# Gate/up additions moved from GpSimd to VectorE, with weight quarters converted on ScalarE and summed as bf16

### Which function is being tuned?

```python
x = x + attn(layernorm(x)) @ wo.T      # 16 heads; each row attends over its own heads
z = layernorm(x)
g = z @ ((gate_w - 128) * gate_scale[:, None]).T     # gate_w, up_w: 8192 x 2048, bytes
u = z @ ((up_w - 128) * up_scale[:, None]).T
x = x + (silu(g) * u) @ ((down_w - 128) * down_scale[:, None]).T
```

### Which lines change?

GpSimd leaves the gate/up stage but for sums of activation quarters, which are cut into pieces of 512 columns (VectorE's into pieces of 2048). ScalarE copies only products 0 and 2 and turns the four weight quarters to bf16; VectorE sums these, reads products 1 and 3 to 6 straight from PSUM, and makes the sums of h. The byte tiles are two instead of four. In the down stage the last of the four output quarters is finished by GpSimd.

```diff
-                e.tensor_tensor(wop[g % 8][:], quarter(i), quarter(k),   # VectorE, bytes
-                                ALU.subtract).then_inc(s_wv, 1)
...
+                e.tensor_tensor(ws[sn % 8][:], wq[v % 2][left][:], wq[v % 2][right][:],
+                                op).then_inc(s_wv, 1)
...
+                        if p == 1:
...
+                            e.tensor_tensor(c21g[b][:], m4[b][:], gu_bank(kb, b, 1),
+                                            ALU.add).then_inc(s_c21[b], 1)
+                        if p == 2:
...
+                            e.tensor_tensor(y[b][:], m3[b][:], gu_bank(kb, b, 1),
+                                            ALU.subtract).then_inc(s_y[b], 1)
+                        if p == 3:
+                            e.wait_ge(s_y[b], kb + 1)
+                            e.tensor_tensor(m3[b][:], m3[b][:], gu_bank(kb, b, 3),
+                                            ALU.add).then_inc(s_c12[b], 1)
+                            e.wait_ge(s_c21[b], kb + 1)
+                            e.tensor_tensor(m4[b][:], m4[b][:], gu_bank(kb, b, 3),
+                                            ALU.subtract).then_inc(s_z[b], 1)
                         if p == 4:
-                            e.wait_ge(s_y[b], kb + 1)
-                            e.tensor_tensor(m2[b][:], m2[b][:], gu_bank(kb, b, 4),
+                            e.tensor_tensor(y[b][:], y[b][:], gu_bank(kb, b, 4),
                                             ALU.add).then_inc(s_c22a[b], 1)
...
+                            e.tensor_tensor(hq(1), h21[b][:], hq(0),
+                                            ALU.add).then_inc(s_hc[b], 1)
+                            e.tensor_tensor(hq(6), h12[b][:], hq(0),
+                                            ALU.subtract).then_inc(s_hc[b], 1)
...
-                        if p >= 4:
-                            e.wait_ge(s_cp[b], 4 * kb + p - 3)
+                        if p in (4, 6):
+                            e.wait_ge(s_cp[b], 2 * kb + p // 2 - 1)
+                        elif p == 5:
+                            e.wait_ge(s_y[b], kb + 1)
                         elif kb >= 1:
...
+                            e.wait_ge((s_z, s_c11a, s_c22, s_c11)[p][b], kb)
...
+                e.activation(wq[v % 2][i][:], gu8[v % 2][:, i * 1024:(i + 1) * 1024], AF.Copy,
                              bias=-128.0).then_inc(s_wa, 1)
...
                 if q == 6:
                     e.wait_ge(s_dd, 24 * f + 16 + tt + 1)
-                    e.tensor_tensor(c12[:, sl], c12[:, sl], bank(tt), ALU.add).then_inc(s_evv, 1)
+                    e.tensor_tensor(fe[:, sl], bank(tt), dsc[:, f * 512:(f + 1) * 512],
+                                    ALU.mult).then_inc(s_evv, 1)
...
+                    e.tensor_tensor(c12[:, sl], c12[:, sl], fe[:, sl], ALU.add).then_inc(s_o11, 1)
```

More of the change, by code:

```diff
@@ L99, in unit, with sum_slot_free @@
     return 0, v % 2, (1,)
[L102 to L108, removed]
+def sum_slot_free(sn):
+    return (sn - 8) // 5, (0, 2, 4, 5, 6)[(sn - 8) % 5]
 def down_by_dve(j):
@@ L232, in build @@
         s_oa = sem("s_oa")
+        s_o11 = sem("s_o11")
+        s_os11 = sem("s_os11")
         ident = at("ident", [128, 128], BF16, P0)
@@ L273, in build @@
                 for b in range(2)]
[L274 to L282, removed]
+        gu8 = [at(f"gu8_{i}", [128, 4096], U8, (R3 + 8192, R2)[i]) for i in range(2)]
+        wq_at = ((R4 + 10240, R4 + 20480, R4 + 8192, R4 + 22528),
+                 (R2 + 4096, R2 + 6144, R2 + 8192, R2 + 10240))
+        wq = [[at(f"wq{i}{k}", [128, 1024], BF16, wq_at[i][k]) for k in range(4)]
+              for i in range(2)]
+        ws_at = (R2 + 12288, R2 + 16384, R0 + 57344, R0 + 61440)
+        ws = [at(f"ws{i}", [128, 1024], BF16, ws_at[i // 2] + 2048 * (i % 2)) for i in range(8)]
+        m4, c21g, m3, y = ([at(f"{name}_{b}", [128, 512], F32,
+                               R0 + 24576 + 4096 * i + 2048 * b) for b in range(2)]
+                           for i, name in enumerate(("m4", "c21g", "m3", "yg")))
+        sg = [[at(f"sg{b}{i}", [128, 512], F32, R0 + 40960 + 2048 * (4 * b + i))
                for i in range(4)] for b in range(2)]
@@ L318, in x2_place, with out_quarter, out_tile @@
                 "p (c s) -> p c s", c=8)[:, :, t % 4 * 128:(t % 4 + 1) * 128]
+        def out_quarter(o):
+            i = o % 32
+            return (21, i) if i < 8 else (12, i - 8) if i < 16 else ((22, 11)[i % 2], (i - 16) // 2)
         def out_place(o):
-            f, quarter, tt = o // 32, (21, 12, 22, 11)[o % 32 // 8], o % 8
+            quarter, tt = out_quarter(o)
             tile = (tt // 4) * 8 + (4 if quarter > 20 else 0) + tt % 4
-            col = (quarter % 2 == 0) * 1024 + f * 512
+            col = (quarter % 2 == 0) * 1024 + o // 32 * 512
             return slice(tile * 128, (tile + 1) * 128), slice(col, col + 512)
         def out_chunk(o):
-            return o // 32 * 56 + (16, 32, 48, 56)[o % 32 // 8] + o % 8
+            quarter, tt = out_quarter(o)
+            return o // 32 * 56 + {21: 16, 12: 32, 22: 48, 11: 48}[quarter] + tt
+        def out_tile(o):
+            quarter, tt = out_quarter(o)
+            return o // 32 * 24 + {21: 0, 12: 8, 22: 16}[quarter] + tt
         block = ctx.enter_context(nc.Block())
@@ L411, in load_gu @@
                 pair, mat, _ = unit(v)
[L412 to L416, removed]
+                if v >= 2:
+                    e.wait_ge(s_wa, 4 * (v - 1))
+                e.dma_start(out=gu8[v % 2][:], in_=gu_t[2 * pair + mat]).then_inc(
+                    s_gu[v % 2], 16)
             def store_h(b, pair, ku):
@@ L435, in load_h, with store_11 @@
                                 in_=a_sc[b].ap()[m, c]).then_inc(s_ar[j % 4], 16)
+            def store_11(f, tt):
+                rows, cols = out_place(32 * f + 17 + 2 * tt)
+                e.wait_ge(s_o11, 8 * f + tt + 1)
+                e.dma_start(out=out_rows[rows, cols],
+                            in_=c12[:, tt * 512:(tt + 1) * 512]).then_inc(s_os11, 16)
             def wait_chunk_done(j):
@@ L444, in _ @@
             load_gu(1)
[L445 to L449, removed]
+            for v in range(2, NU + 4):
                 if v < NU:
                     load_gu(v)
-                pair, mat, blocks = unit(v - 5) if v >= 5 else (0, 0, ())
+                pair, mat, blocks = unit(v - 4) if v >= 4 else (0, 0, ())
                 if mat:
                     for b in blocks:
-                        store_h(b, pair, (v - 6) // 2 - b)
-                if v == NU + 2:
+                        store_h(b, pair, (v - 5) // 2 - b)
+                if v == NU + 1:
                     e.wait_ge(s_p[0], 7 * (NU - 2))
@@ L497, in _ @@
                             s_y1b[o % 4], 16)
-                    if out_chunk(o) == j - 1:
+                    if out_chunk(o) == j - 1 and out_quarter(o)[0] != 11:
                         rows, cols = out_place(o)
                         e.wait_ge(s_oa, o + 1)
[L501 to L513, removed]
+                        e.dma_start(out=out_rows[rows, cols],
+                                    in_=ot[out_tile(o) % 4][:]).then_inc(
+                            s_os[out_tile(o) % 4], 16)
+                if 57 <= j < 65:
+                    store_11(0, j - 57)
+            rows, cols = out_place(62)
+            e.wait_ge(s_oa, 63)
+            e.dma_start(out=out_rows[rows, cols], in_=ot[47 % 4][:]).then_inc(s_os[47 % 4], 16)
+            for tt in range(8):
+                store_11(1, tt)
             for i in range(4):
-                e.wait_ge(s_os[i], 16 * 16)
+                e.wait_ge(s_os[i], 16 * 12)
+            e.wait_ge(s_os11, 16 * 16)
         @block.gpsimd
@@ new lines, in _ @@
+            piece = [slice(i * 512, (i + 1) * 512) for i in range(8)]
+            for i in piece:
+                e.tensor_tensor(x2s1[0][:, i], x2q[0][0][0][:, i], x2q[0][1][1][:, i],
+                                ALU.add).then_inc(s_xp, 1)
+            e.wait_ge(s_ymm, NQ)
+            e.wait_ge(s_tea, NT + 12)
+            e.wait_ge(s_ted, NT + 12)
+            for i in piece:
+                e.tensor_tensor(x2s5[1][:, i], x2q[1][0][0][:, i], x2q[1][0][1][:, i],
+                                ALU.add).then_inc(s_xp, 1)
@@ L580, in _ @@
+            e.wait_ge(s_tea, 2 * NT)
+            e.wait_ge(s_ted, 2 * NT)
+            for i in piece:
+                e.tensor_tensor(x2s1[1][:, i], x2q[1][0][0][:, i], x2q[1][1][1][:, i],
+                                ALU.add).then_inc(s_xp, 1)
             for f in range(2):
@@ L593, in _ @@
                                         ALU.subtract).then_inc(s_dd, 1)
+                for tt in range(8):
+                    sl = slice(tt * 512, (tt + 1) * 512)
+                    e.wait_ge(s_evv, 40 * f + 32 + tt + 1)
+                    e.wait_ge(s_oa, 32 * f + 17 + 2 * tt + 1)
+                    e.tensor_tensor(c12[:, sl], c12[:, sl], fe[:, sl], ALU.add).then_inc(s_o11, 1)
```

(140 more changed lines are left out.)

86 lines of the change are left out of this document (47 added, 39 removed).

### What does the profiler show before the change?

The page is one execution under the profiler, slowest core; times in us unless marked ns, Lnnn a source line. Parts: engine busy times, 40 slices in busy tenths (PEclk is TensorE's granted clock), DMA queues, the critical chain, the costliest instruction groups (busy, mean ns, idle before and its releaser), DMA issues.

```text
span 3597.4 us, 49168 instructions; the slowest of 8 cores (3581.2 to 3597.4 us)
## 1 busy us (share of the span) xinstructions
PE 3354.3 (93%) x16192; PEld 1542.4 (43%) x16192; DVE 1787.9 (50%) x1938; ACT 1013.4 (28%) x1862; POOL 1382.4 (38%) x951
## 2 busy tenths in 40 slices
PE   4899999999997999999999999999998899999998
PEld 2444444445553444444444444444443344444443
DVE  2300000037767766676677667666766233552255
ACT  2411111136553333233333333332333111001200
POOL 0000000000005777777777777777677101200120
PEclk9999999999998999999999999999999999999999
DMA  6555444235541234324333442343242866795565
GB/s 138 135 103 107 90 92 95 64 135 194 193 152 59 47 57 65 54 44 65 59 53 50 65 59 47 57 65 52 46 65 57 252 193 184 228 275 182 184 194 186
DMA packets 197878, 399.81 MB, mean 111 GB/s; under 512 B 45568, under 2 KB 119424, under 8 KB 191360
## 3 DMA queue, kind: packets, MB, share of 16 engines
q1 hardware_dynamic: 186112, 346.34, 39.5%
q0 software_dynamic: 9216, 33.56, 5.5%
q10 hardware_dynamic: 2304, 16.78, 1.1%
HBM read 312.74 MB, written 117.44 MB: 120 GB/s over the span
## 4 chain that ended last, share of the span: by engine, by line
PE 49%; POOL 19%; issue 15%; DVE 8%; DMA 5%; ACT 3%; DVEq 1%; ACTq 0%; POOLq 0%; SPq 0%
PE ps L1036 21%; PE ps L882 16%; PE ps L955 6%; PE ps L1008 5%; POOL m L553 4%; DMA xrow<-x_own 4%; POOL hx L578 3%; DVE wop L646 3%; POOL m L555 2%; POOL hx L576 2%; POOL hx L573 2%; POOL hx L574 2%; ACT m L1190 2%; POOL c21g L543 2%; POOL hx L577 1%
## 5 line engine op out<-in xcount | busy, mean ns | idle before, releaser
L1008 PE MATMUL ps<-x2q,wop 128*128 128x512 bf16 x4096 | 925.8, 383 | 77.7 <-ACT m L1190 76.2
L1036 PE MATMUL ps<-wdb,har 128*128 128x512 bf16 x3584 | 776.9, 380 | 14.3 <-DMA har<-a_sc 10.0
L1008 PE MATMUL ps<-x2s,wop 128*128 128x512 bf16 x3072 | 692.2, 380 | 38.3 <-DVE m L756 28.2
L1008 PEld LDWEIGHTS ps<-x2q,wop 128*128 128x128 bf16 x4096 | 402.1, 99 | 579.4 <-issue 112.9
L1036 PEld LDWEIGHTS ps<-wdb,har 128*128 128x128 bf16 x3584 | 351.0, 98 | 440.2 <-issue 19.9
L1008 PEld LDWEIGHTS ps<-x2s,wop 128*128 128x128 bf16 x3072 | 298.1, 98 | 415.1 <-issue 66.1
L882 PE MATMUL ps<-xnT,pw 128*128 128x512 bf16 x2048 | 442.2, 379 | 0.0
L1190 ACT ACTIVATE m<-ps 128x512 f32<-128x512 f32 x512 | 284.5, 598 | 546.6 <-PE ps L1008 529.6
L697 DVE TENSOR_REDUCE nmx<-ps 128x4 f32<-128x512 f32 x64 | 43.3, 677 | 584.1 <-PE ps L932 583.8
L646 DVE SCALAR_TENSOR_TENSOR wop<-gu 128x1024 bf16<-128x1024 uint8 x198 | 331.9, 1703 | 0.0
L543 POOL TENSOR_TENSOR c21g<-m,m 128x512 f32<-128x512 f32 x128 | 186.2, 1473 | 368.4 <-ACT m L1190 368.4
(11 more groups left out here) (86 smaller groups left out, 2790.6 us busy)
## 6 DMA issues: line engine op xcount, KB each, us to landing
har<-a_sc SPq DMA_DIRECT2D x224, 512.0 KB, 4.7
a_sc<-hx SPq DMA_DIRECT2D x64, 896.0 KB, 12.8
gu<-gu_t SPq DMA_DIRECT2D x66, 512.0 KB, 4.6
xrow<-x_own SPq DMA_DIRECT2D x16, 1024.0 KB
xr<-x_own SPq DMA_DIRECT2D x16, 1024.0 KB, 5.0
y_sc<-xr ACTq DMA_DIRECT2D x16, 1024.0 KB, 4.2
uq<-wd_t SPq DMA_DIRECT2D x32, 512.0 KB, 9.3
y1b<-y_sc SPq DMA_DIRECT2D x64, 256.0 KB, 6.3
```

The source lines that it names most:

```text
L1008: ins = e.matmul(gu_bank(kb, b, p), wop[g % 8][:, c * 128:(c + 1) * 128], x2[:, c * 512:(c + 1) * 512], start=(c == 0), stop=(c == 7))
L1036: ins = e.matmul(bank(tt), har[j % 4][:, (tt // 4) * 2048 + cc * 512 + (tt % 4) * 128: (tt // 4) * 2048 + cc * 512 + (tt % 4 + 1) * 128], ...
```

### What were the times without the change?

| | before |
|---|---|
| time, median of 3 runs | 3601.61 us (3598.4 to 3604.28) |
| the profiled execution: time, span | 3598.96 us, 3597.4 us |
| TensorE matmul busy | 3354.3 us (93%) |
| VectorE busy | 1787.9 us (50%) |
| GpSimd busy | 1382.4 us (38%) |
| ScalarE busy | 1013.4 us (28%) |
| chain that ended last | TensorE 49%, GpSimd 19%, issue 15%, VectorE 8% |

### Faster or slower?

Change in run time: -4.2%.

The changed kernel took 3441.89, 3451.55 and 3455.39 us where the kernel before took 3598.4, 3601.61 and 3604.28 us: a ratio of 0.9578, 95% interval 0.9545 to 0.9612, so 4.2% or some 150 us faster.

A forecast was written before the change was run, and what follows sets the result against it. TensorE was taken to set the pace without reaching it, held up by waits for PSUM banks. About 110 us from gate/up's pace, 20 from its ends and 5 from the kernel's end made 135 us: 3466 us, range 3435 to 3520.

The forecast's parts named there:

- The pace of the gate/up stage: Gate/up stage: TensorE's unit of 112 matmuls goes from 26.0 us towards the down stage's 24.1, about 110 of 125 us back.
- The reason given for it: Gate/up stage: 125 us lost waiting for PSUM banks, released by a relay from ScalarE to GpSimd to VectorE; GpSimd leaves it.
- The weight half: Gate/up stage: VectorE's five weight sums a unit become bf16, at 0.57 us each, 2.9 us a unit.
- VectorE has room: Gate/up stage: VectorE needs 22 us in an up unit and 14 us in a gate unit, below TensorE's 24.1 us.
- The term of the pace: Gate/up stage: the gain from a faster steady pace of TensorE, about 110 of 125 us.
- The ends of the stage: Opening and closing of gate/up, where TensorE idles 18 and 19 us: 20 us of the sum recovered.
- The kernel's end: End of the kernel: three VectorE operations a tile become one with a GpSimd addition behind it, for about 5 us.
- The way to a slower kernel: Gate/up stage: VectorE needs 33 us in up units, 28.6 us a unit on the mean; about 3743 us, chance of slower 0.05.

### Why was the prediction right?

The prediction was 3466 us, 135 us less; measured were 3442 to 3455 us for 3598 to 3604 us, 150 us less. The main cause is that TensorE no longer waits, in the gate/up stage, for a GpSimd whose program has ten sums of h in front of the next unit's first additions: with these ten sums alone moved to VectorE the kernel took 3480 us, 118 us less. The prediction had the place and the engine right, and its sum came close in part by luck, since one term was 12 us too large and another 12 us too small. Point by point:

- **The pace of the gate/up stage is where the gain lies: right.** It was put at 110 us out of 125, by bringing a unit of 112 matmuls from 26.0 us to the 24.1 us of the down stage. Measured on the slowest core: 24.4 us a unit, 98 us over 62 units.
- **The reason given for it was half right.** It said that TensorE loses its time waiting for PSUM banks released by a relay through GpSimd, and that taking GpSimd's additions out shortens it. The main cause is narrower: the ten sums of h that GpSimd made after each up unit stood in its queue in front of the next gate unit's first additions, which began 11.5 us after product 3 of that unit had started; ScalarE's silu waited for them, and the copy that frees a bank stood behind the silu. With nothing but these ten sums moved to VectorE the kernel took 3480 us, 118 us less, and TensorE ran at 928 matmuls in 200 us, its full pace, while GpSimd still made all its additions of products and VectorE still made operands from bytes. So the eight additions straight from PSUM were not needed for the pace. How much of this gain is the order of GpSimd's work and how much its smaller amount is not shown: the ten sums were never left on GpSimd behind the additions.
- **The weight half was counted as room on VectorE; it is also a cure of the same wait.** With the weight operands alone summed as bf16 (and the store of h issued in front of the load of bytes) the kernel took 3504 us, 94 us less. GpSimd's sums of h had taken 2.13 us beside byte operands and 1.15 us without; they now took at most 1.6 us, so the queue was about 3 us shorter, and TensorE's loss fell from 3.8 to about 1 us in a pair of units. The two cures overlap: together, 118 and 94 us are more than the 150 us of the whole change.
- **VectorE has room: right, but with a condition that wasn't named.** The prediction put VectorE's work at 22 us in an up unit. A sum of 512 bf16 columns took 0.42 us, not 0.28, one of 1024 took 0.69, not 0.57, and an h product 0.75, not 0.68, so these durations add up to some 24.5 us, no longer below the 24.1 us of TensorE; but the gate unit has only 14.3 us, and VectorE was busy 145 to 150 of 200 us where TensorE ran at full pace. The condition is that GpSimd leaves VectorE's sums alone. With GpSimd given 13 additions a unit that nobody reads, the same sums took up to 1.31 us and the kernel 3700 us; on two cores of that run, where VectorE never waited for a store in the steady stretch, the slower sums by themselves lengthened the stage by some 105 us. The Trainium skill, on the page "SBUF — State Buffer", section "Who interferes with whom", says that a VectorE instruction with two inputs in SBUF contends with a GpSimd instruction that reads SBUF, and that the pair of ports they share is an exclusive lock. The traces agree: the sums with both inputs in SBUF grew, VectorE's additions with one input in PSUM stayed at 0.68 us in all kernels, and in the kernel before a weight operand that met a GpSimd addition of 7.93 us ended 1.1 us after it, having taken 7.66 us instead of 1.2.
- **The term of the pace was 12 us too large.** The new wait that it missed: VectorE's first h product of an up unit waits for the store of the unit before, which landed 18.0 us after its issue where it had been 12.8, and was issued late, behind a load of bytes that waits for its buffer (147.6 us of VectorE's time in 1000 us on the slowest core). Two of the eight cores lost by it: they took 1569.8 and 1573.2 us from the first to the last matmul of gate/up, the other six 1557.0 to 1559.0. With the store in front of the load all eight took 1557.3 to 1558.7, and TensorE ran at 929 in 200 us; the kernel's time, 3443 to 3450 us, didn't move beyond the spread of the cores.
- **The ends of the stage were mis-sized, 20 us for what gave some 32.** The prediction expected additions over 4096 columns to stop holding up VectorE, and the last h to no longer pass through GpSimd. Before the stage, VectorE made four such additions and the first operands from bytes, and TensorE waited 4.71 and 2.61 us behind them; the granted clock from 1050 to 1100 us was 0.90, and is 1.00 in the changed kernel. This stretch, from the first matmul of the output projection to the first of gate/up, is 15 us shorter. (Gate/up begins 19.9 us earlier on the slowest core, but 4.9 us of that lie ahead of the stretch and are not shown to come from the change.) Within the stage the opening and the closing give 17 us: TensorE starts 206 matmuls for 140 from 1100 to 1150 us, where GpSimd's addition over 4096 columns had held up VectorE for 7.66 us and TensorE for 5.17. The closing moved more than it shrank: the 8.87 us that TensorE waited for a copy in the last units are gone, but it now waits 9.3 us for the first loads of h, and starts 144 matmuls in the 50 us from 2650 us on, where 233 fit.
- **The kernel's end: 5 us forecast, 5.3 us measured.** The rest of the down stage gave 4 us more.

The way to a slower kernel that the prediction named, VectorE falling behind in up units, didn't come about in the change itself; in the kernel with GpSimd kept busy by unread additions it did (3700 us).

### What carries over to other kernels?

When a helper engine is in the chain, look at what stands in front of the urgent instruction in its program, not only at how busy it is: GpSimd was busy 147 of 200 us, and moving ten sums that nothing urgent waited for gave 118 of 150 us. Before moving work to an engine, price it with the other engine's load as it will be, since VectorE's sums from SBUF cost 0.42 or up to 1.31 us by what GpSimd did. The engine that issues the transfers is such a queue too: when a load in front waits longer for its buffer, the store behind it is late. The weight operands alone summed as bf16 lost 487 us in that order, and gained 94 us with each store issued a unit earlier, in front of the load.

### What did the runs show of the hardware that was not expected?

GpSimd and VectorE slowed each other both ways: a GpSimd sum of 512 bf16 columns took 1.15 us, and 2.13 us beside VectorE's operands from bytes; those took 1.22 us with GpSimd idle, 2.13 to 2.17 us beside its sums of h, and once 7.66 us beside its addition over 4096 columns. The store of h (896 KB) took 18.0 us to land in the changed kernel and 12.8 us before, with the same bytes. Cores of one execution differed by 32 us (3421.6 to 3453.5 us): from 1400 to 2400 us cores 0 to 3 never waited for the store of h, cores 6 and 7 waited 136.4 and 147.6 us.
